# A recommendation tower on one core: the third quarter's link and top layers by parts of 32 samples

## The edit

The third quarter takes the path of the fourth: `WHOLE = 2` quarters go whole, and `TAILS = 8` parts go by column groups. `dense_parts`, `permute`, `link_part`, `turn_u`, `top1_part`, `turn_h1`, `top2_part` and their partners on ScalarE and VectorE run eight times instead of four; `dense1` covers two quarters instead of three. The lists of all three engines have a new order. The core of the diff, with TensorE's list from strip 24 on:

```diff
+WHOLE = 2
+TAILS = PARTS * (QUARTERS - WHOLE)
...
-        dense1 = sb("dense1", [P, K1, (QUARTERS - 1) * QB])
+        dense1 = sb("dense1", [P, K1, WHOLE * QB])
...
-        dense_part = sb("dense_part", [P, PARTS, P])
+        dense_part = sb("dense_part", [P, TAILS, P])
...
             def permute(part):
                 q, r = divmod(part, PARTS)
                 pe.wait_ge(cross_chosen, crossed_by(part))
-                after(pe, pairs_ready, r)
+                after(pe, pairs_ready, part - PARTS * WHOLE)
...
+                after(pe, dense_part_ready, r // PARTS)
+                first = QB * WHOLE + PB * r
+                at = P * (r % PARTS)
                 for k in range(KTOP):
-                    lhsT = bl_rep[:, k, :] if k < KZ else dense_sb[:, k - KZ, LAST * QB + PB * r:LAST * QB + PB * (r + 1)]
+                    lhsT = bl_rep[:, k, :] if k < KZ else dense_sb[:, k - KZ, first:first + PB]
                     for c in range(K1):
-                        mm = pe.matmul(pW[PB * c:PB * (c + 1), P * r:P * (r + 1)], lhsT, w1_sb[:, k, P * c:P * (c + 1)],
+                        mm = pe.matmul(pW[PB * c:PB * (c + 1), at:at + P], lhsT, w1_sb[:, k, P * c:P * (c + 1)],
...
             def link_part(r):
 
-                pe.wait_ge(hz_ready, LAST)
+                q, at = WHOLE + r // PARTS, r % PARTS
+                pe.wait_ge(hz_ready, WHOLE)
                 after(pe, u_rooted, r)
                 pe.wait_ge(pairs_ready, r + 1)
...
             stage_t(31)
-            top1(2, 0, 1)
-            stage_u(31)
-            top1(2, 1, 2)
-            top1(2, 2, 3)
-            top1(2, 3, 4)
-            stage_p(14)
-            stage_z(13)
-            link_part(0)
-            top2(2)
-            stage_m(15)
-            permute(13)
-            turn_u(0)
-            sum_u(0)
-            stage_p(15)
...
+            permute(12)
+            top2_part(2)
+            stage_p(14)
+            sum_u(3)
+            turn_u(3)
+            stage_u(31)
+            stage_m(15)
+            top1_part(3)
+            link_part(4)
+            stage_z(13)
+            turn_h1(3)
+            stage_p(15)
+            stage_m(16)
+            top2_part(3)
+            stage_p(16)
```

More of the change, by code:

```diff
@@ L707, in _ @@
             idle_products(0, 4)
+            transpose_x()
             stage_t(1)
-            transpose_x()
-            stage_u(1)
+            idle_products(0, 1)
             sum_x()
             first_dense(0)
-            idle_products(0, 1)
+            stage_u(1)
+            first_dense(1)
             stage_t(2)
-            first_dense(1)
+            first_dense(2)
             stage_u(2)
+            first_dense(3)
+            stage_t(3)
+            dense_parts(0)
+            stage_u(3)
             stage_m(0)
-            stage_t(3)
-            first_dense(2)
-            stage_u(3)
+            dense_parts(1)
             stage_p(0)
-            first_dense(3)
             stage_t(4)
-            dense_parts(0)
+            dense_parts(2)
             stage_u(4)
-            dense_parts(1)
-            dense_parts(2)
+            stage_m(1)
+            stage_t(5)
             dense_parts(3)
-            stage_t(5)
-            stage_m(1)
-            prepare_link(0, 1)
             stage_u(5)
             stage_p(1)
+            dense_parts(4)
+            stage_t(6)
+            dense_parts(5)
+            stage_u(6)
+            dense_parts(6)
+            dense_parts(7)
+            stage_t(7)
+            stage_z(0)
+            stage_u(7)
+            stage_m(2)
+            stage_t(8)
+            prepare_link(0, 1)
+            stage_u(8)
+            stage_p(2)
+            stage_m(3)
             prepare_link(1, 2)
-            stage_t(6)
+            stage_t(9)
             prepare_link(2, 3)
+            stage_u(9)
+            stage_p(3)
             prepare_link(3, 4)
[L744 to L753, removed]
-            stage_z(1)
[L755 to L766, removed]
+            stage_t(10)
+            stage_z(1)
             stage_u(10)
@@ L778, in _ @@
             stage_u(12)
-            idle_products(5, 2)
+            idle_products(5, 1)
+            stage_m(5)
             stage_t(13)
-            stage_z(3)
             stage_u(13)
-            stage_m(5)
             stage_p(5)
+            link(0, -1, 0)
             stage_t(14)
-            idle_products(6, 1)
+            link(0, 0, 1)
             stage_u(14)
+            link(0, 1, 2)
+            stage_t(15)
             stage_m(6)
-            link(0, -1, 0)
-            stage_t(15)
@@ L794, in _ @@
-            link(0, 0, 1)
             stage_u(15)
+            stage_z(4)
             stage_p(6)
-            link(0, 1, 2)
             link(0, 2, 3)
+            link(0, 3, 4)
             stage_t(16)
-            stage_z(4)
-            link(0, 3, 4)
+            stage_m(7)
             stage_u(16)
-            stage_m(7)
+            stage_z(5)
+            transpose_z(0)
+            stage_p(7)
             stage_t(17)
-            stage_p(7)
-            transpose_z(0)
+            top1(0, 0, 1)
@@ L809, in _ @@
             stage_u(17)
-            stage_z(5)
-            top1(0, 0, 1)
+            stage_z(6)
             top1(0, 1, 2)
             top1(0, 2, 3)
+            top1(0, 3, 4)
             stage_t(18)
-            top1(0, 3, 4)
+            stage_m(8)
             stage_u(18)
-            stage_z(6)
+            stage_z(7)
             stage_t(19)
-            stage_m(8)
-            stage_z(7)
+            stage_p(8)
             stage_u(19)
-            stage_p(8)
             top2(0)
+            link(1, -1, 0)
@@ L827, in _ @@
             stage_t(20)
-            idle_products(9, 1)
+            link(1, 0, 1)
             stage_u(20)
+            link(1, 1, 2)
+            stage_t(21)
+            link(1, 2, 3)
+            stage_u(21)
             stage_m(9)
-            link(1, -1, 0)
-            stage_t(21)
+            link(1, 3, 4)
             stage_p(9)
[L835 to L838, removed]
+            stage_m(10)
             stage_t(22)
-            link(1, 3, 4)
+            transpose_z(1)
@@ L842, in _ @@
             stage_u(22)
-            stage_m(10)
+            stage_z(8)
             stage_t(23)
-            stage_z(8)
+            stage_p(10)
             stage_u(23)
-            stage_p(10)
-            transpose_z(1)
-            stage_z(9)
+            top1(1, 0, 1)
+            top1(1, 1, 2)
+            permute(8)
+            top1(1, 2, 3)
+            stage_m(11)
             stage_t(24)
-            stage_m(11)
+            top1(1, 3, 4)
             stage_u(24)
             stage_p(11)
-            top1(1, 0, 1)
@@ L857, in _ @@
-            top1(1, 1, 2)
+            stage_z(9)
+            link_part(0)
             stage_t(25)
-            top1(1, 2, 3)
+            top2(1)
             stage_u(25)
+            sum_u(0)
+            turn_u(0)
+            permute(9)
             stage_z(10)
-            top1(1, 3, 4)
+            top1_part(0)
             stage_t(26)
+            link_part(1)
+            turn_h1(0)
+            stage_u(26)
             stage_m(12)
-            stage_u(26)
-            stage_z(11)
-            stage_p(12)
@@ L871, in _ @@
[L871 to L875, removed]
+            stage_t(27)
+            sum_u(1)
+            top2_part(0)
+            stage_p(12)
+            stage_u(27)
+            turn_u(1)
+            permute(10)
+            stage_z(11)
+            top1_part(1)
             stage_t(28)
-            link(2, 1, 2)
+            link_part(2)
             stage_u(28)
-            link(2, 2, 3)
+            stage_m(13)
@@ L882, in _ @@
             stage_t(29)
-            link(2, 3, 4)
-            stage_m(13)
+            turn_h1(1)
+            sum_u(2)
+            permute(11)
+            stage_p(13)
             stage_u(29)
+            top2_part(1)
+            link_part(3)
+            turn_u(2)
             stage_z(12)
-            stage_p(13)
             stage_t(30)
-            transpose_z(2)
-            permute(12)
+            top1_part(2)
             stage_u(30)
+            turn_h1(2)
             stage_m(14)
@@ L917, in _ @@
+            turn_u(5)
+            sum_u(5)
             permute(14)
[L918 to L921, removed]
+            top1_part(5)
+            link_part(6)
+            turn_h1(5)
             stage_z(15)
-            turn_h1(1)
-            sum_u(2)
-            top2_part(1)
+            top2_part(5)
+            turn_u(6)
+            sum_u(6)
             stage_z(16)
-            turn_u(2)
+            top1_part(6)
             permute(15)
-            top1_part(2)
@@ L930, in _ @@
[L930 to L937, removed]
+            turn_h1(6)
+            link_part(7)
+            top2_part(6)
+            turn_u(7)
+            sum_u(7)
+            top1_part(7)
+            turn_h1(7)
+            top2_part(7)
             sum_y()
@@ L1025, in copy_pairs @@
```

(322 more changed lines are left out.)

259 lines of the change are left out of this document (107 added, 152 removed).

## The computation

```python
x = layer_norm(dense_t @ Wd.T, gd, bd)
y = layer_norm(jnp.einsum('bnd,ed->bne', sparse_t, Ws), gs, bs)
y = jnp.einsum('bne,pn->bep', y, Wsi)
y = layer_norm(y, gsi, bsi)
T = jnp.concatenate([x[:, None, :], jnp.swapaxes(y, 1, 2)], axis=1)
Z = jnp.einsum('bnd,bmd->bnm', T, T)
out = layer_norm(Z[:, TRIL_I, TRIL_J] @ Wl.T, gl, bl)   # 512 wide, 384 in use
h = jnp.concatenate([out * mask, r_dense_t], axis=1)
h = jnp.maximum(h @ W_top1 + b_top1, 0.0)
h = jnp.maximum(h @ W_top2 + b_top2, 0.0)
y = h @ W_top3
```

## The kernel as it stood

| | |
|---|---|
| profiled execution | 178.06 us |
| its span | 176.2 us |
| TensorE, VectorE, ScalarE, GpSimd busy | 152.9, 131.2, 111.2, 102.9 us |
| chain that ended last | PE 62%, ACT 13%, DVE 8%, issue 8%, POOL 4%, DMA 3% |
| last gather issued, last piece of the gather on the chain | 136.5 us, 15.9 us |
| last `stage_t` on the chain | 142.5 us |
| TensorE, fourth quarter: `permute`, `turn_u`, `turn_h1`, constant row, `sum_u` | 2.2, 1.7, 1.7, 1.6, 1.0 us busy |
| TensorE, three whole quarters: constant row, `transpose_z` | 3.2, 1.6 us busy |
| TensorE, `dense_parts` | 3.4 + 2.5 us busy |
| TensorE, `first_dense` | 6.3 us busy |
| TensorE, `idle_products` | 10.0 us busy, 36 records for 18 products |

### Its profile

One profiled execution on the slowest core, in us unless ns is written; L12 is line 12 of the kernel. 1 busy time (PEld: TensorE's weight loads), 2 busy tenths in 40 slices (PEclk: granted clock), 3 DMA queues, 4 the chain that ended last, 5 costly groups with the idle time before them and its releaser, 6 DMA issues.

```text
span 176.2 us, 6074 instructions
## 1 busy us (share of the span) xinstructions
PE 152.9 (87%) x2380; PEld 106.1 (60%) x2380; DVE 131.2 (74%) x339; ACT 111.2 (63%) x355; POOL 102.9 (58%) x108
## 2 busy tenths in 40 slices
PE   6995999999887897798988899987969999988663
PEld 3383375855465675546785647665745797867451
DVE  3863428958768898889978999898597889958221
ACT  3120563664977678778867987976486987656330
POOL 2777777777777777777777777777777200000000
PEclk9999799999999999999999999999999999999999
DMA  4646762621111111111111111111111000000000
GB/s 111 181 122 168 237 174 78 212 46 24 35 23 32 24 22 34 24 30 28 33 23 33 23 30 28 24 32 24 26 29 23 19 0 7 4 4 4 4 7 1
DMA packets 8819, 8.72 MB, mean 50 GB/s; under 512 B 4477, under 2 KB 5559, under 8 KB 8791
## 3 DMA queue, kind: packets, MB, share of 16 engines
q0 software_dynamic: 3328, 3.41, 9.8%
q1 hardware_dynamic: 5319, 4.87, 9.4%
q10 hardware_dynamic: 144, 0.05, 0.1%
HBM read 8.33 MB, written 0.00 MB: 47 GB/s over the span
## 4 chain that ended last, share of the span: by engine, by line
PE 62%; ACT 13%; DVE 8%; issue 8%; POOL 4%; DMA 3%; ACTq 0%; DVEq 0%
PE pM L532 8%; PE pZ L559 7%; PE pT L520 7%; PE pL L589 6%; PE pA L544 6%; PE pW L685 4%; POOL emb L395 4%; DVE crossed L1532 3%; PE pW L619 3%; PE pT L511 3%; PE pL L607 2%; ACT embs L993 2%; PE pW L499 2%; DMA emb<-in_tables,rows_sb 2%; PE pL L631 2%
## 5 line engine op out<-in xcount | busy, mean ns | idle before, releaser
L395 POOL DMA_INDIRECT emb<-in_tables,rows_sb x104 | 102.7, 988 | 34.4 <-issue 31.4
L993 ACT ACTIVATE embs<-emb,rstd 128x64 f32<-128x64 f32 x104 | 27.9, 336 | 4.2 <-DVE rstd L1485 4.1
L532 PE MATMUL pM<-mix_sb,embs 128*128 128x192 f32 (+4 forms) x130 | 21.1, 305 | 1.8 <-ACT embs L993 1.8
L1495 DVE SCALAR_TENSOR_TENSOR y<-pA,gs_sb,shift 128x1024 f32<-128x1024 f32 (+1 forms) x17 | 20.9, 1231 | 2.0 <-PE pA L544 1.9
L532 PEld LDWEIGHTS pM<-mix_sb,embs 128*128 128x128 f32 x130 | 19.4, 191 | 4.0 <-ACT embs L993 3.2
L520 PE MATMUL pT<-gram,embT 128*128 128x128 f32 x104 | 19.2, 299 | 2.7 <-ACT embT L974 2.5
L1521 DVE TENSOR_TENSOR tx<-y,rstd 128x512 f32<-128x512 f32 (+1 forms) x34 | 21.0, 659 | 0.1
L544 PE MATMUL pA<-m_sb,ws_sb 64*128 64x512 f32 (+1 forms) x68 | 18.4, 616 | 2.8 <-ACT m_sb L1001 2.8
L974 ACT ACTIVATE embT<-pT 128x256 f32<-128x256 f32 (+1 forms) x32 | 10.9, 342 | 15.5 <-PE pT L511 15.1
L520 PEld LDWEIGHTS pT<-gram,embT 128*128 128x128 f32 x104 | 15.1, 195 | 9.3 <-ACT embT L974 6.9
L1505 DVE TENSOR_REDUCE ss<-sq 128x32 f32<-128x1024 f32 (+1 forms) x17 | 19.5, 1148 | 1.5 <-ACT sq L1007 1.5
(11 more groups left out here) (130 smaller groups left out, 237.0 us busy)
## 6 DMA issues: line engine op xcount, KB each, us to landing
emb<-in_tables,rows_sb POOLq DMA_INDIRECT x104, 2.4
w_sb<-in_w SPq DMA_DIRECT2D x5, 256.0 KB, 3.0
wl_sb<-in_wl SPq DMA_DIRECT2D x4, 256.0 KB, 4.2
dense_sb<-in_dense SPq DMA_DIRECT2D x1, 512.0 KB
w_sb<-in_w SPq DMA_DIRECT2D x1, 512.0 KB
fold_sb<-in_fold SPq DMA_DIRECT2D x1, 256.0 KB
wsi_sb<-in_wsi SPq DMA_DIRECT2D x1, 208.0 KB, 2.5
wd_sb<-in_wd SPq DMA_DIRECT2D x1, 128.0 KB
```

The lines of the kernel that those rows point to most:

```text
L395: pool.indirect_dma_start(emb[:, q, pair, D_SPARSE * half:D_SPARSE * (half + 1)], None, tables[:, :], bass.IndirectOffsetOnAxis(rows_sb[:, ...
L532: mm = pe.matmul(pM[:, PROJ * first:PROJ * (first + count)], embs[:, u.q % 2, t, :], mix_sb[:, col:col + count, :].rearrange("p b c -> p ( ...
L993: a = act.activation(embs[:, q % 2, k, cols], emb[:, q, k, cols], ACT.Copy, scale=rstd1[:, r % 2, at:at + 1])
L1495: dve.scalar_tensor_tensor(y2[:, n % 2, 0:2 * u.size].rearrange("e (h b) c -> e h (b c)", h=2), pA[:, :].rearrange("e (h w) -> e h w", h=2 ...
```

## Measured

Slower: a run takes 1.0% more time than it did.

The changed kernel takes 182.24 us (median of 20 runs, 179.0 to 186.19), the kernel before 179.55 us (20 runs beside them). The ratio of the times is 1.0104, with a 95% interval of 1.0057 to 1.015. This ratio, like those of the experiments, is taken from each kernel's runs within 1.5% of its fastest (7 of the 20 of the changed kernel), and the ratio of the two medians is larger, 1.015. The change makes the kernel about 1% slower.

The account below looks back on a forecast made before the run. The prediction took TensorE's order of work as the bound, closely followed by VectorE. A tail gain of 3 us, less about 1 us taken back by extra products before it, led to 177.4 us, range 172.5 to 183.

Parts of the forecast that it names:

- TensorE's order of work is the bound: Where the change acts: TensorE binds, busy 38.0 of 42 us from 100 to 142 us, VectorE close at 35.8.
- 8 us more real work: On TensorE: 16 us for four more parts, minus 10.8, plus 5, minus 2, gives 8 us more.
- The extra products before the last strip take back about 1 us: Ahead of the last strip at 142 us: added products cost about 1 us of the 3 us tail gain.
- The prediction's own other side: From 40 to 142 us: 8 us of products do not fit, last strip some 5 us later, 182 us; slower had 0.30.
- After the last strip the tail shortens by 3 us: After 142 us: part products replace the third quarter's first and second layer, VectorE enters one unit ahead; gain 3 us.
- The eight idle products: On TensorE: eight of 18 products on zeros go, about 4 us, taken as mostly filler.

## Looking back

### Why the prediction was wrong

**The main cause.** The four added parts give TensorE more to do between strips 20 and 31 than it had idle time for. From VectorE's product of strip 20 to the last strip's first product on TensorE, its busy time rose from 37.9 to 44.0 us. Its idle time took up 2.0 of these 6.1 us (4.0 before, 2.0 after), and the last strip came 4.1 us later, at a clock of 1.00 in both traces. With 128 of the third quarter's products left out and every wait, copy and call kept, the ratio to the kernel before fell from 1.0104 to 0.9928 (0.9882 to 0.9974). Products on zeros put into the same stretch of the kernel before, 5.3 us of them, made that kernel slower as well, by 1.5% (0.7 to 2.3).

**"TensorE's order of work is the bound": right.** It was named as the bound from 100 to 163 us, closely followed by VectorE. From 100 to 142 us TensorE's idle time went from 4.0 to 2.0 us, while VectorE's busy time fell from 35.8 to 32.2.

**"8 us more real work": right in kind and about in size.** Without the products on zeros TensorE's busy time rose by 10.2 us, of which some 1.4 us is the time at the low clock. By the pieces of the chain of work that ended last, a part costs 0.49 (permuting) + 1.09 (link) + 0.86 (first layer) + 0.47 (second) + 0.46 + 0.47 (two turns) + 0.17 (row sums) = 4.0 us, 16 us for four, as estimated. The layers themselves cost no more by parts than whole: link 4 x 1.09 = 4.4 us against 1.1 + 4 x 0.86 = 4.5. The excess is the moving of data around them, 4 x 1.6 = 6.4 us against 0.5 for the three transposes.

**"The extra products before the last strip take back about 1 us": this step failed.** They took 4.1 us (5.9 by VectorE's product of that strip). The prediction saw that only 4 us were idle there, and counted on the second quarter's whole layers to move a strip earlier, where there was more room. They did start earlier (the second quarter's link at 97.9 instead of 101.4 us), but what then stood before the last strip was still 6.1 us more than before, and only 2.0 us of idle time could be used. The prediction's own other side, the last strip some 5 us late and 182 us in the end, was the case that came.

**"After the last strip the tail shortens by 3 us": too large by the prediction's own mark.** From TensorE's first product of the last strip, the 142 us of the prediction, to the last result it took 30.9 instead of 31.8 us, 0.9 us less. Counted from VectorE's product of that strip it is 2.7 us (27.46 instead of 30.15), but the new list puts some 2.4 us of other products between the strip's two products on TensorE, so part of this is work moved ahead of the mark. With 0.9 gained and 4.1 lost, the last result came 3.2 us later, where the forecast had 3 gained and 1 lost.

**The clock was not thought of.** The eight idle products that went were counted as mostly filler. In the new list TensorE stood idle once for 1.82 us (busy 0.62 of 2 us from 66 us on) and then ran at 1.2 instead of 2.4 GHz for a little over 3 us. In the trace of the kernel before it had two gaps of 1.19 and 1.18 us there (busy 1.07 and 0.86 of 2 us from 68 to 72 us) and kept its clock. With two of the remaining fillers moved into the gap the clock stayed whole, and the ratio fell from 1.0104 to 1.0027 (0.9978 to 1.0077). The page "TensorE: Matmul & The Clock Gate" of the Trainium skill (Part 1) has the reduced clock as the default that activity releases, and two levels of this gate with none in between; the trace agrees, with 0.50 from 70 to 72 us and 1.00 from 66 to 68. A dip costs a run of the changed kernel a good deal: its two runs with a mean clock of 1.00 took 179.0 and 179.15 us, the other 18, at 0.969 to 0.990, took 180.5 to 186.2. But that the change lost this clock is not shown. Of 47 runs of the kernel before only one had a mean clock of 1.00 (178.69 us), and their median, 0.979, is as low as the changed kernel's 0.98; the one trace of that kernel has its dip elsewhere, from 18 to 20 us.

**Together.** Leaving out the 128 products gave back 1.8%, moving the filler 0.8%, and both together 2.3% (ratio 0.9879, 0.9805 to 0.9952); each is known to some half a per cent. A new order as the cause of the loss is ruled out by this: with the products left out, the order kept and the mean clock at 0.98 as in the runs of the kernel before, the kernel is 0.7% faster than before, although TensorE still has 6 us more to do.

**What stays open.** How much of the 1% by which the change is slower is the clock's: no trace shows where the clock falls in most runs of the kernel before. And how much of the 1.8% is the products' run time and how much the number of instructions. With the products of link and first layer cut to 32 columns but none left out, the ratio was 0.9987 (0.9932 to 1.0042), not to be told from the 1.0027 without that cut, and TensorE's busy time fell by only 1.5 us.

### What to carry to other kernels

Before work by parts takes the place of whole work, price the steps that move data in and out of the parts, and look for room in the very stretch where they land; a tail made 0.9 us shorter is worth nothing if its start moves 4.1 us. Measure a delay and the tail behind it from the same mark as the forecast, and check that no work was moved across it. Before products on zeros are removed, see what the granted clock does where they stood, in several runs and not in one trace; here a dip was mended by moving two fillers into the gap, with none added.

### What the runs showed of the hardware

TensorE stood still for 1.4 to 2.5 us in the middle of a loop of products that has no wait in it: 1.44 us at 132.9 us in the changed kernel's first layer by parts, 1.76 us and 1.47 us with two fillers moved, 2.48 us with the third quarter's products cut to 32 columns as well. All four traces with some 3,090 TensorE records show at least one gap of 1.4 us or more between 100 and 160 us in which nothing was waited for; the two with 2,831 records have 0.8 and 1.1 us there, and the kernel before, with 2,380, has 0.6. The gaps begin at most 1.5 us behind a load on the instruction queue (at 131.6 us in the changed kernel, at 122.2 us and 131.8 us with the fillers moved, at 122.4 us with the 32 columns). That they are waits for code is thus argued and not shown; no run changed the loads alone. The page "Runtime: NRT & Kernel Launch" of the Trainium skill (Instruction fetch mechanics) says that code comes in blocks of 16 KiB and that crossing into one is mostly hidden. The block agrees (24 loads, 0.39 MB); as for "mostly hidden", one or two such gaps stand against 24 loads, and whether these are loads that were not hidden no run here shows. After the gap of 2.48 us the granted clock was 0.50 from 126 to 128 us.
